# One unbroken scatter of the tokens to compact expert slots, with a wait for the landing of every eight scatters

## What was changed

The routing is no longer done in quarters. The logits of all 32 tiles come first (maximum and exponential in two halves), then one prefix count over all tiles, then the totals of the experts, then all first slots and all second slots. Slots are compact: each expert's region starts on a multiple of 512 behind the one before, 23 x 512 = 11776 slots in all, and SyncE loads supertile t from slots 512t onwards, with no table of blocks. The shared expert's first product waits for the low part of its input, which VectorE makes after the first slots are placed. GpSimd issues the 32 first scatters, then the 32 second ones, and after every eighth it waits until all scatters so far have landed. The padding is written once, by one DMA, during the output projection behind the first attention, from a tile that GpSimd fills there; the expert weights are loaded behind it. VectorE makes the low parts that GpSimd made before.

```diff
-SLOTS = 9 * TOK
+SLOTS = SLOT_TILES * ST
...
 # moe_0, GpSimd
-            pool.wait_ge(*padded)
-            for q in range(NQ):
-                for i in range(K):
-                    pool.wait_ge(chain, at["placed", q, i])
-                    for t in range(q * QT, (q + 1) * QT):
-                        nc.gpsimd.indirect_dma_start(slot_rows, bass.IndirectOffsetOnAxis(ap=slot[i][:, t:t + 1], axis=0),
-                                                     stage[i][:, t, :], None).then_inc(sent, 16)
+            pool.wait_ge(prepared, FILLED + K)
+            pool.wait_ge(*padded)
+            for i in range(K):
+                pool.wait_ge(chain, at["placed", i])
+                for t in range(TILES):
+                    if i and t % TPS == 0:
+                        pool.wait_ge(chain, at["copied", t // TPS])
+                    nc.gpsimd.indirect_dma_start(slot_rows, bass.IndirectOffsetOnAxis(ap=slot[i][:, t:t + 1], axis=0),
+                                                 stage[i][:, t, :], None).then_inc(sent, 16)
+                    if t % QT == QT - 1:
+                        pool.wait_ge(sent, 16 * (i * TILES + t + 1))
...
 # moe_0, VectorE
-            for s in range(NST // 2):
+            for s in range(NST):
                 for_logits(s)
             dve.wait_ge(prepared, FILLED)
-            quarter(0)
-            for s in (4, 5):
-                for_logits(s)
-            quarter(1)
-            for s in (6, 7):
-                for_logits(s)
-            quarter(2)
-            quarter(3)
+            shift(0)
+            split_shared()
+            signal(nc.vector.tensor_copy(numbers[:, :], numbers_int[:, :]))
+            two_largest(0)
+            shift(1)
+            mark(0)
+            two_largest(1)
+            mark(1)
+            dve.wait_ge(chain, count[0])
+            choose()
+            number()
+            place(0)
+            make_xl(0)
+            make_xl(1)
+            dve.wait_ge(chain, count[0])
+            place(1)
+            for s in range(NST):
+                stage_rows(1, s * TPS, (s + 1) * TPS)
+                at["copied", s] = count[0]
+                gap()
             table()
...
 # moe_0, SyncE
-            sp.wait_ge(chain, at["table"])
             sp.wait_ge(sent, 16 * 2 * TILES)
             for t in range(NT):
-                b = sp.value_load(block_no[0:1, t:t + 1], min_val=0, max_val=SLOTS // ST - 1)
...
-                rows = slot_rows[bass.ds(b * ST, ST), :].rearrange("(p i) c -> p (i c)", i=TPS)
+                rows = slot_rows[t * ST:(t + 1) * ST, :].rearrange("(p i) c -> p (i c)", i=TPS)
...
 # moe_0, TensorE
-            for s in range(NST // 2 + 1):
-                if s < NST // 2:
+            for s in range(NST + 1):
+                if s < NST:
                     turn(s)
                 if s:
                     logits(s - 1)
-            pe.wait_ge(w_hi, 2)
-            pe.wait_ge(prepared, SHARED_LO)
+            count()
+            pe.wait_ge(chain, at["shared"])
             for n in range(NSHARED + 6):
...
 # transformer
-            def pad_slots(sp, g):
-                rows = slot_rows[bass.ds(lin(g, STEP, 0), STEP), :].rearrange("(p a m) c -> p a (m c)", p=P, m=3)
-                sp.dma_start(rows, a_q[:, 0:3 * ROW].unsqueeze(1).broadcast_to([P, STEP // P // 3, 3 * ROW])).then_inc(padded, 16)
...
+            def load_and_pad(sp):
+                for dst, src in shared:
+                    sp.dma_start(dst, src).then_inc(shared_loaded, 16)
+                sp.wait_ge(pad_made, 2)
+                rows = slot_rows.rearrange("(p a m) c -> p a (m c)", p=P, m=PADS)
+                sp.dma_start(rows, pad.unsqueeze(1).broadcast_to([P, 4, PADS * ROW])).then_inc(padded, 16)
+                for dst, src in parts:
+                    sp.dma_start(dst, src).then_inc(weights_loaded, 16)
```

More of the change, by code:

```diff
@@ L247, in prepare, with project_0 @@
             self.nc.gpsimd.memset(t[self.MROW:self.MROW + 1, :, :].bitcast(F32), 1.0).then_inc(done, 1)
-def project_0(k, x_in, w_q, w_k, w_v, then_load, scr_q, scr_k, scr_v, operands, ring, v1, weights, pad):
+def project_0(k, x_in, w_q, w_k, w_v, then_load, scr_q, scr_k, scr_v, operands, ring, v1, weights):
     nc, sem = k.nc, k.sem
@@ L447, in project_0, with attention @@
         return store_rest, [stores(s) for s in range(NST - DEPTH, NST)], [v_stores(s) for s in range(NST - VDEPTH, NST)]
-def attention(k, name, HG, VD, scale, operands, out, work, begin, before_loads, lent=(), each_step=None,
+def attention(k, name, HG, VD, scale, operands, out, work, begin, before_loads, lent=(),
               PARTS=1, BURST=1, HALVES=2):
@@ L1138, in keep, with moe_0 @@
         self.nc.vector.tensor_copy(self.a_v[:, :, :], self.v_ps[:, :].rearrange("p (n o) -> p n o", o=D))
-def moe_0(k, c, wr, b_fc, b_projT, b_proj_s, wf, wp, h, stage, slot_rows, pair_rows, padded, absorb_sources, a_q, a_v):
+def moe_0(k, c, wr, b_fc, b_projT, b_proj_s, wf, wp, h, shared_loaded, stage, slot_rows, pair_rows, padded,
+          absorb_sources, a_q, a_v):
     nc, sem = k.nc, k.sem
@@ L1148, in moe_0 @@
     NQ = 4
-    QT, QS = TILES // NQ, NST // NQ
+    QT = TILES // NQ
+    HT, HS = TILES // 2, NST // 2
     NSHARED = NST * NCH
@@ L1166, in moe_0 @@
     ysb = [sb(f"y{i}", [P, ST]) for i in range(2)]
-    lg, gt, sl, hit = sb("lg", [P, TILES, E]), sb("gt", [P, QT, E]), sb("sl", [P, QT, E]), sb("hit", [P, QT, E])
+    lg, gt, sl, hit = (sb(n, [P, TILES, E]) for n in ("lg", "gt", "sl", "hit"))
     pr, rep = (sb(n, [P, TILES, E + PAD]) for n in ("pr", "rep"))
     top, srt = (sb(n, [P, TILES, 8]) for n in ("top", "srt"))
-    sm, first, second, both = (sb(n, [P, QT]) for n in ("sm", "s0", "s1", "s2"))
-    chosen, pre0, pre1 = (sb(n, [P, LEAD + QT, E], BF16) for n in ("ch", "pre0", "pre1"))
+    sm, first, second, both = (sb(n, [P, TILES]) for n in ("sm", "s0", "s1", "s2"))
+    chosen, pre0, pre1 = (sb(n, [P, LEAD + TILES, E], BF16) for n in ("ch", "pre0", "pre1"))
     below, every = sb("below", [P, P], BF16), sb("every", [P, P], BF16)
[L1173 to L1179, removed]
+    numbers_int, numbers = sb("ni", [1, NT], I32), sb("nf", [1, NT])
+    whole, ends0, ends1 = (sb(n, [P, E + 4]) for n in ("whole", "ends0", "ends1"))
+    starts = sb("starts", [P, E])
+    passed, passed_n, expert = sb("pa", [1, NT, E]), sb("pn", [1, NT]), sb("expert", [1, NT], I32)
     slot = [sb(f"slot{i}", [P, TILES], U32) for i in range(2)]
@@ L1194, in moe_0 @@
     y_ps, yT_ps = [y_one, l_ps[0]], [yT_one, l_ps[1]]
[L1195 to L1200, removed]
+    below_ps, total_ps = [l_ps[0][:, HT * E + n * E:HT * E + (n + 1) * E] for n in range(2)]
+    xT_ps = [xT_one, yT_one]
     (prepared, chain, xT_done, kept, xl_ready, l_done, summed, pr_ready, w_hi, fc_done, h_ready, hl_ready, y_done, y_kept, yT_done,
@@ L1228, in quarter_loaded @@
         return x_loaded[q], 16 * (tiles_on(q) + i + 1)
[L1230 to L1236, removed]
+    XL_AT = {4 * s - 6: s for s in range(2, NST)}
     ROUND_FROM = 8
@@ L1277, in _, with make_xl @@
             next_n = [0]
+            def make_xl(s):
+                cols = slice(s * ST, (s + 1) * ST)
+                tt(xl[:, cols], xs[:, cols], xh[:, cols].bitcast(F32), ALU.subtract).then_inc(xl_ready, 1)
             def gap():
@@ L1292, in gap, with shift @@
                     add_shared(s)
[L1294 to L1304, removed]
-                for t in range(q * QT, (q + 1) * QT):
-                    signal(nc.vector.max(srt[:, t, :], pr[:, t, 0:E]))
-                    if t % QT in (1, 4, 7):
-                        gaps()
+            def shift(half):
+                tiles = slice(half * HT, (half + 1) * HT)
+                logits = l_ps[half][:, 0:HT * E].rearrange("p (t e) -> p t e", e=E)
+                dve.wait_ge(l_done, (half + 1) * HS)
+                link(reduce(sm[:, tiles], logits, AXX, ALU.max))
+                signal(tt(lg[:, tiles, :], logits, wide(sm[:, tiles]), ALU.subtract))
+                at["shifted", half] = count[0]
@@ L1309, in quarter, with two_largest, mark @@
+            def two_largest(half):
+                tiles = slice(half * HT, (half + 1) * HT)
+                dve.wait_ge(pr_ready, half + 1)
+                link(*[nc.vector.max(srt[:, t, :], pr[:, t, 0:E]) for t in range(half * HT, (half + 1) * HT)])
+                signal(tt(top[:, tiles, 0:K], srt[:, tiles, 0:K], srt[:, tiles, 0:K], ALU.max))
+            def mark(half):
                 dve.wait_ge(chain, count[0])
-                link(tt(top[:, tiles, 0:K], srt[:, tiles, 0:K], srt[:, tiles, 0:K], ALU.max))
@@ L1311, in quarter, with split_shared @@
-                for t in range(q * QT, (q + 1) * QT):
+                for t in range(half * HT, (half + 1) * HT):
                     signal(nc.vector.match_replace(rep[:, t, :], top[:, t, :], pr[:, t, :], -1.0))
-                    if t % QT in (3, 7):
-                        gaps()
+            def split_shared():
```

(170 more changed lines are left out.)

49 lines of the change are left out of this document (14 added, 35 removed).

## What the kernel has to compute

```python
def _moe_forward(x, Wfc_s, bfc_s, Wproj_s, bproj_s, Wr, Wfc, bfc, Wproj, bproj):
    xf = x.reshape(Bb * Tt, C)                                   # 4096 x 128
    shared = new_gelu(xf @ Wfc_s + bfc_s) @ Wproj_s + bproj_s    # 128 -> 512 -> 128
    probs = jax.nn.softmax(xf @ Wr, axis=-1)                     # 8 experts
    topk_p, topk_i = jax.lax.top_k(probs, 2)
    topk_p = topk_p / jnp.sum(topk_p, axis=-1, keepdims=True)
    gate = jnp.zeros((N, 8)).at[jnp.arange(N)[:, None], topk_i].add(topk_p)
    routed = jnp.zeros_like(xf)
    for e in range(8):
        h = new_gelu(xf @ Wfc[e] + bfc[e]) @ Wproj[e] + bproj[e]
        routed = routed + h * gate[:, e:e + 1]
    return (shared + routed).reshape(Bb, Tt, C)

x = x + _L0_attn_ref(_layernorm(x), ...)
x = x + _L0_ffn_ref(_layernorm(x), ...)     # the block above
x = x + _L1_attn_ref(_layernorm(x), ...)
x = x + _L1_ffn_ref(_layernorm(x), ...)
```

## Baseline

| | |
|---|---|
| time, median of 3 runs | 2112.9 us (2111.49 to 2114.19) |
| profiled execution, its own time | 2116.18 us |
| its span | 2113.4 us |
| granted TensorE clock, mean | 0.934 |
| PE busy | 1899.1 us (90%) |
| DVE busy | 1436.4 us (68%) |
| ACT busy | 1207.4 us (57%) |
| POOL busy | 633.0 us (30%) |
| DMA, mean | 106 GB/s |

### Its profile

The page is one execution under the profiler, slowest core; times in us unless marked ns, Lnnn a source line. Parts: engine busy times, 40 slices in busy tenths (PEclk is TensorE's granted clock), DMA queues, the critical chain, the costliest instruction groups (busy, mean ns, idle before and its releaser), DMA issues. The chain is left out here.

```text
span 2113.4 us, 40438 instructions
## 1 busy us (share of the span) xinstructions
PE 1899.1 (90%) x9931; PEld 1188.8 (56%) x9933; DVE 1436.4 (68%) x6262; ACT 1207.4 (57%) x2247; POOL 633.0 (30%) x972
## 2 busy tenths in 40 slices
PE   5899999999996669985899999999999994699998
PEld 3455555555545558862455555555555484588786
DVE  6788777777846778867666666666666527477776
ACT  5266556655665759963355555555555573355554
POOL 4011111111112755760011111111112102367675
PEclk9699999999997889987899999999999995799999
DMA  7435444444422121236946465554645301546652
GB/s 210 120 82 85 84 77 88 77 83 80 93 67 90 47 76 52 72 87 215 302 96 140 105 135 116 121 129 108 142 106 131 73 1 64 139 110 121 134 117 61
DMA packets 119072, 223.91 MB, mean 106 GB/s; under 512 B 16765, under 2 KB 58763, under 8 KB 117937
## 3 DMA queue, kind: packets, MB, share of 16 engines
q1 hardware_dynamic: 111712, 208.02, 42.9%
q0 software_dynamic: 4992, 8.48, 1.3%
q10 hardware_dynamic: 2256, 6.21, 1.0%
HBM read 163.01 MB, written 60.93 MB: 106 GB/s over the span
## 5 line engine op out<-in xcount | busy, mean ns | idle before, releaser
L683 DVE CUSTOM_DVE_ANT_0 a1ms<-a1S,mask_q 128x128 bf16<-128x128 f32 (+1 forms) x758 | 387.8, 553 | 172.6 <-issue 168.1
L740 ACT ACTIVATE a1work<-a1T 128x512 f32<-128x512 f32 x576 | 331.5, 597 | 295.6 <-PE a1T L842 295.0
L683 DVE CUSTOM_DVE_ANT_0 a0ms<-a0S,mask_q 128x384 bf16<-128x384 f32 (+2 forms) x752 | 379.9, 553 | 108.2 <-issue 99.4
L740 ACT ACTIVATE a0work<-a0T 128x512 f32<-128x512 f32 x576 | 330.9, 597 | 206.7 <-PE a0T L842 195.2
L821 PE MATMUL a1O<-a1work,a1v 128*33 128x512 f32 (+3 forms) x1536 | 304.2, 496 | 1.0 <-POOL a1work L651 0.9
L842 PE MATMUL a0T<-a0qT,a0kT 128*128 128x512 f32 (+3 forms) x768 | 270.6, 399 | 13.1 <-ACT a0work L740 5.1
L842 PE MATMUL a1T<-a1qT,a1kT 97*128 97x512 f32 (+3 forms) x768 | 263.2, 391 | 1.9 <-DMA a1qT<-a1mr 1.9
L781 PE MATMUL a0S<-a0kS,a0qS 128*128 128x384 f32 (+2 forms) x752 | 234.1, 368 | 31.8 <-DVE a0held L680 17.9
L842 PEld LDWEIGHTS a1T<-a1qT,a1kT 97*128 97x128 f32 x768 | 131.6, 189 | 201.5 <-ACT a1work L740 144.5
L842 PEld LDWEIGHTS a0T<-a0qT,a0kT 128*128 128x128 f32 x768 | 134.2, 192 | 170.6 <-ACT a0work L740 121.8
L781 PE MATMUL a1S<-a1kS,a1qS 96*128 96x128 f32 (+1 forms) x758 | 219.8, 351 | 2.3 <-DVE a1held L680 1.4
(11 more groups left out here) (335 smaller groups left out, 3368.2 us busy)
## 6 DMA issues: line engine op xcount, KB each, us to landing
m_gb<-scr_g SPq DMA_DIRECT2D x32, 1024.0 KB, 9.7
a1qT<-scr_q SPq DMA_DIRECT2D x93, 256.0 KB, 4.1
a1qS<-scr_q SPq DMA_DIRECT2D x90, 256.0 KB, 6.4
scr_slots<-a_q SPq DMA_DIRECT2D x16, 1170.0 KB, 6.3
a1kT<-scr_k SPq DMA_DIRECT2D x93, 128.0 KB, 4.9
a1kS<-scr_k SPq DMA_DIRECT2D x90, 128.0 KB, 7.1
scr_q<-p_own SPq DMA_DIRECT2D x16, 512.0 KB, 5.3
scr_q<-attn SPq DMA_DIRECT2D x16, 512.0 KB, 6.8
```

The source lines that it names most:

```text
L683: nc.vector.tensor_tensor_reduce(masked_s[spare][:, 0:c1 - c0], buf[:, 0:c1 - c0], k.mask_q[:, SEQ - w + c0:SEQ - w + c1], 1.0, NEVER, ALU ...
L740: nc.scalar.activation(prob_of(g, p)[:, h, :], t_ps[slot % 2][:, :], ACT.Exp, scale=scale)\
```

## On the chip

About level: a run takes 0.36% more time than it did.

| | before | after |
|---|---|---|
| median of 16 runs, us | 2114.17 (2111.08 to 2122.07) | 2122.39 (2116.76 to 2133.32) |
| ratio, 95% interval | | 1.0036 [1.0023, 1.0049] |
| span of the profiled execution, us | 2113.4 | 2118.9 |
| granted TensorE clock, mean | 0.934 | 0.934 |
| PE busy | 1899.1 us (90%) | 1880.2 us (89%) |

The account below looks back on a forecast made before the run. The prediction took GpSimd's chain of scatters to bound the kernel where the change acts. It summed 2112.9 + 22 (later first load of slots) + 2 - 1 (padding out of the first attention) = 2136 us, range 2122 to 2149.

Parts of the forecast that it names:

- the stalls look tied to the loop rather than to the padding, so I count 1 us: First attention: taking the padding writes out gives back only 1 us, despite TensorE's 31.8 us idle before its score matmuls.
- the strongest way to be wrong: First attention: padding writes cause all idle time before score matmuls; near 30 us back, end at 2107 us; chance of faster 0.06.
- The later first scatter: Start of the routing stretch: the first scatter starts near 698.5 us in place of 686.6, 12 us later.
- the logits of four supertiles: Routing start: four supertiles' logits take 7.7 us (665.5 to 673.2), eight about twice that, until 681.
- marking, counting and placing: Routing, before the first scatter: this work for 32 tiles at once takes 17 to 18 us.
- The scatter chain: Routing, first scatter to first load of slots: 82 us of scatters plus 19 us of landing waits, 101 us.
- 2.4 us for each of eight waits: GpSimd's scatter chain: eight waits for a landing add 19 us, of which the end before holds one.
- the median of 0.96: GpSimd's scatter chain: 0.96 us per scatter and about 0.3 us of issue; 64 scatters at 1.28 us take 82 us.
- The shared expert: Under the scatters: starts near 700 us, runs unbroken, ends between 785 and 800, adds at most a few us.

## Review

### Why the prediction was wrong: it took the writes in the attention for free

**The main cause.** The kernel became 8 us slower (2114.17 to 2122.39 us, ratio 1.0036 [1.0023, 1.0049]) because two changes of about 20 us almost cancel. The stretch from the begin of the first feed-forward block to the first load of slots grew from 113.3 to 138.8 us, by 25.5. The 16 padding writes that left the first attention had cost it about 20 us: put back alone, to a tensor that nothing reads, they brought the changed kernel to 2140.62 us. The block begins 21.4 us earlier without them. The landing waits are what is left over: without them the changed kernel took 2114.19 us, the time of the kernel before (ratio 0.9996 [0.9981, 1.0011]).

**The step that failed: "the stalls look tied to the loop rather than to the padding, so I count 1 us".** That was the prediction's price for taking the padding out of the first attention. It saw TensorE idle for 31.8 us ahead of the score matmuls there, against 2.3 in the second attention, and named the padding writes as the strongest way to be wrong. It then dismissed them because the idle time looked tied to the loop. Both were true at once. In the changed kernel the same 16 writes of 1170 KB, to a tensor that nothing reads, at the end of each step, brought the time to 2140.62 us, and five stops of VectorE, 19.3 us in all and up to 4.4 us long, came back. With writes of a third of the size it took 2124.49 us, and with the full writes in the middle of the step 2123.33 us. A stop belongs to a point of the loop, where VectorE pauses for 1.57 us in any case; a write that fills the DMA engines then (over 90% busy for 3.5 us) stretches it to 4.18 us, and TensorE and ScalarE stop behind it.

That VectorE waits there for its own instructions is inferred, though closely: no wait of the profile covers up to 3.0 us of the stop, a packet of an instruction queue starts as the write drains (at 221.8 us, 2.1 us after VectorE stopped), and VectorE goes on 2.0 to 2.2 us behind the start of that packet in each of the five passes, in the kernel after as in the kernel before. No run shows whose packet it is. The runs do show that the size and the place of the writes decide, and that their number and the bytes in all do not.

Idle time alone would not have given the price either. Without the writes TensorE's idle time ahead of the score matmuls fell by 12.0 us (31.8 to 19.8), and rose by 2.0 elsewhere in the attention. Its three large groups of matmuls there were busy for 12.2 us less (658.8 to 646.6), as the granted clock no longer fell to 0.50 behind the stops. Together that is 22 us. The kernel before reached the first of these passes 2.5 us earlier, so that 20 remain.

**The later first scatter: right in kind, too small.** Forecast were 12 us, measured are 17.0 (21.2 us from the begin of the block before, 38.2 after). The logits of eight supertiles took until 665.6, 21.6 us behind the begin, where the prediction counted 16. It had read the row at 673.2 of the kernel before as the logits of four supertiles; that row reduces 64 columns, eight experts of eight tiles, and so has the logits of two. In the kernel after they come 2.45 us apart. The clock is no part of the difference, as it was 0.50 (1.2 GHz) in this stretch in both kernels. Then VectorE's chain of marking, counting and placing took 16.5 us with nothing beside it, where 17 to 18 were estimated. The granted clock by stretch in the kernel after (PE, PEld, DVE, ACT and POOL busy; then the clock, DMA share and GB/s):

```profile
644.00:683.00 39.00, 21.34 (x101) 20.65 (x102) 28.79 (x171) 10.38 (x19) 4.08 (x16) 0.50 0.21 86
683.00:783.00 100.00, 52.27 (x223) 39.24 (x221) 50.68 (x105) 52.50 (x89) 70.00 (x64) 0.79 0.13 43
```

**The scatter chain: right sum by luck, from two wrong terms.** Forecast were 101 us from the first scatter to the load, measured 100.6. The prediction added 2.4 us for each of eight waits, 19 us. But a landing wait costs 1.6 us of idle time in place of the 0.3 us of a plain gap, and there are seven, so 9.3 us, and 2.3 us for the last landing, 12 us in all and not 19: the landing of 2.3 us runs from the start of the scatter, and 0.97 us of it have passed when GpSimd begins to wait. The Trainium skill, "DMA: Bandwidth & Descriptors", section "Anatomy of one DMA — SWDGE (gpsimd) path", gives a fit of 2.0 us plus the bytes divided by 436e3; for the 66.6 KB of one scatter that is an estimate of 2.15 us, and the trace's 2.3 agrees. The other term went the other way: the scatters averaged 1.11 us (70.8 us for 64) against 1.02 before (65.4), and the prediction had taken the median of 0.96; with the gaps between them that is 90 us in place of 82.

**The shared expert: off the path, and much shorter than forecast.** It was to end between 785 and 800 us. TensorE was done with it at 744 and then stood idle for 41.5 us until the slots were loaded. The prediction gives no sum for its end. Adding up the matmuls' durations of 0.40 us would come out too long: one starts 0.23 us after the other at the full clock (739.38, 739.61, 739.84 in the timeline), since their durations overlap. The Trainium skill says at the head of "Perfetto Trace Analysis" that matmul busy time is a bad metric for how close a kernel is to roofline, because matmuls are pipelined; the trace agrees that they overlap, with 0.40 us of duration at 0.23 us of pitch. It cost nothing here, as the scatters came later anyway. It does show what the unbroken dispatch wastes: before, shared work and routing were spread over the whole chain of scatters; after, 41.5 us of TensorE are empty.

**The rest.** From the first load on, the changed kernel takes 1336.1 us against 1334.7. Direct addresses in place of the table brought nothing that can be seen.

### What to carry to other kernels

A DMA that nobody waits for soon is not free: a large one that fills all DMA engines for some microseconds can stop an engine that has no data in it, when it meets a certain point of a loop. A stop of 4 us can cost more than its length: here TensorE's granted clock fell to 0.50 behind it. Where an engine idles under "issue" for several microseconds, look at what the DMA engines carry just then, and move the transfer by part of a step, or split it, before assuming that the idle time belongs to the loop. Where a forecast adds terms, price what the change takes away as carefully as what it adds; here the larger part of the error was a gain that had been named and not counted. And check how many tiles a row covers before it is scaled up.

### What the runs showed of the hardware that was not expected

- A write of 1170 KB from SyncE's queue keeps the DMA engines over 90% busy for 3.5 us and stretches a stop of VectorE from 1.57 to 4.18 us; one of 390 KB leaves it at 1.84 us at most.
- Behind a stop of TensorE of 3.79 us its granted clock was 0.50 from 224.6 to 231.2 us, where it was 1.00 in the kernel without the writes.
- 19.2 MB of writes over an attention of about 500 us cost 18 us at one place of the step (2140.62 us against 2122.39), and about 1 us at another (2123.33 us), which is within the noise.
- A wait for the landing of a scatter adds 1.3 us to the gap behind it, although the landing takes 2.3 us; taking seven such waits away saved 6.4 of the 9.3 us of idle time, since the scatters then averaged 1.15 us in place of 1.11.
